# Packing the kept edges in blocks, a second group normalised in two batches, and TensorE's order to match

## The chip, the cores and the metric

One core of a Trainium2 chip runs the kernel. The metric is the device time of one execution in microseconds. The program runs on five engines beside each other: TensorE (PE in the rows; its weight loads PEld), VectorE (DVE), ScalarE (ACT), GpSimd (POOL) and SyncE (SP), which sends most transfers.

## What is computed

Two graph layers on a feature matrix `x` (1354 x 512), each followed by an addition and a layer norm, with a 0/1 adjacency matrix `adj` (1354 x 1354, about 1.2% ones, all ones on the diagonal) and 10,000 pairs of nodes:

```python
# layer 0: per head, scores only for the given pairs
q = (x[sub] @ Wq.T + bq).reshape(-1, 8, 64)
k = (x[obj] @ Wk.T + bk).reshape(-1, 8, 64)
att = ((q * k).sum(-1) / 8).T
scores = zeros((8, n, n)).at[:, sub, obj].set(att)
scores = where(adj == 0, -inf, scores)
scores = scores.at[:, di, di].set(1e-07)
x = layernorm(x + softmax(scores, 2).sum(0) / 8 @ x)
# layer 1: a symmetric, degree-normalised adjacency
s = (adj + adj.T) * 0.5 + eye(n);  d = s.sum(1) ** -0.5
x = layernorm(x + (adj @ (d[:, None] * s * d[None, :])) @ x)
```

Only a pair whose entry of `adj` is one (a kept edge) has a score that counts. With these inputs the kept edges fit in one tile of 128, so every runtime loop over tiles runs once.

## The kernel before

The 1354 rows are 11 chunks of 128 (the last has 74). All of `adj` transposed (`at`) and `adj + adj.T + 2I` (`bm`) lie in SBUF as f16; an f32 operand of a product is split into a high and a low f16 term (`terms`), so every product of chunk i with step k is two matmuls of 128 x 512, and a whole chunk is 22 of them, ending in one PSUM bank.

The order of the work, engine by engine, is written out by hand:

- **The gathers.** GpSimd sends 79 indirect gathers (L438), one for each column of the pairs, that fetch the adjacency entry of every pair into `kept`. All of them count on one semaphore, `kept_in`.
- **The first product, A·x** (L655, `together`): chunks 0 to 5 (GROUP_A) run step by step in k, then 6 to 10 (GROUP_B). ACT evacuates them into `u` (L521).
- **The first norm.** For a group, `dense_rows` on VectorE adds `u` to `x` (L921), takes statistics (L925, L929) and the variance (L934); ACT takes roots (L538); `dense_finish` makes the factors (L858 to L866); ACT normalises a row and makes its high term (`norm_and_high`, L542 and L549); VectorE makes the low term (`low_term`, L870). PARTS has two groups, rows 0 to 5 and rows 6 to 10. ACT's order is: normalise rows 0 to 2, evacuate GROUP_B, normalise 3 to 5, roots of the second group, normalise 6 to 10. SyncE stores `u` and the normalised rows of a group to memory (L398, L402), and ACT waits for all stores of `u` before it overwrites it.
- **The second product, B·X.** Chunks 0 to 4 (AHEAD) run step by step in k (L655), each k as soon as its low term is there; the others run one at a time (L631, `in_turn`): 5, 6 and 7, then the ranks, then 8, then the packing, then 9, and 10 inside loop 4. ACT evacuates each (L572) and loads the exponential's table after chunk 8 (L579).
- **The packing.** When all of `kept` is there, VectorE marks the kept pairs (L959), counts them along each partition (L960) and TensorE sums over the partitions (L693, L694). VectorE adds that base to get each edge's rank (L964), works out the number of tiles (L967), and builds a 0/1 matrix from the ranks, 16 columns of pairs at a time (`onehot`, L986, five times). TensorE multiplies it with the edges' codes, 79 matmuls of 3 columns (L703), and the result is the list of kept edges, `slots` (L995).
- **The scores.** GpSimd gathers the rows of x of the kept edges (L453), TensorE transposes them (L715), ACT copies them (L584), and TensorE forms k and q (L718, L721). Loop 2 (L1016 to L1064, TensorE L727 and L730) compares edges and takes the softmax's maximum and exponentials; loop 3 (L735, L739) sums and makes each edge's change of the output; loop 4 (L755, chunk 10, L762) turns that into changed rows.
- **The last product** (L619, L631) and the last norm follow.

## Time and profile before

| | |
|---|---|
| median of 3 runs | 331.08 us (330.75 to 332.44) |
| the profiled execution | 330.48 us, its span 328.9 us |
| mean granted TensorE clock | 0.797 |
| busy share of the span | PE 64%, PEld 27%, DVE 43%, ACT 26%, POOL 27% |

In the rows, times are us from the span's start. The granted clock is 1.00 at TensorE's 2.4 GHz level and 0.50 at its 1.2 GHz level; a 128 x 512 f16 matmul follows the one before it after 0.21 us at the first and 0.43 us at the second. Behind a row, in brackets, stand the idle time of the engine before the instruction and what ended it.

### The profile page before, as it was taken

The page shows a single profiled execution, that of the slowest core. Times are in us where ns is not written, and L with a number is a line of the kernel's source. Part 1 is how long each engine was busy: PE and PEld are TensorE (multiplying, and loading weights), DVE is VectorE, ACT ScalarE, POOL GpSimd, SP SyncE. Part 2 cuts the span into 40 slices and gives each one's busy share as a digit, 9 for nine tenths or more (in the row PEclk, how much of TensorE's full clock was granted, in tenths as well). Part 3 has the DMA queues.
Part 4 walks back from the last instruction along what each step waited for, and adds up shares of the span by engine and source line. Part 5 has one row for each costly group of instructions (what it writes and reads, how often), then busy time and mean ns, then how long its engine had stood idle before and what let it go on. Part 6 is the DMA issues. An engine that isn't in the chain of part 4 may idle for free.

```text
span 328.9 us, 3057 instructions
## 1 busy us (share of the span) xinstructions
PE 209.8 (64%) x872; PEld 88.6 (27%) x872; DVE 139.9 (43%) x329; ACT 86.0 (26%) x132; POOL 90.4 (27%) x107
## 2 busy tenths in 40 slices
PE   0086122222222499999939999894516399999992
PEld 0032000000000034444414446541213134444440
DVE  5887891000000004960863007204658553448642
ACT  4176750000000005726244313020020031214522
POOL 5777777777775000000000000201701100000000
PEclk9999655555555569999978999599555879999997
DMA  5999994000000000099145000100621073001402
GB/s 207 361 368 326 369 394 111 0 0 0 0 0 0 0 0 0 0 288 288 66 128 166 0 0 2 54 10 0 225 74 39 24 259 114 0 0 64 161 37 77
DMA packets 16074, 34.67 MB, mean 105 GB/s; under 512 B 3960, under 2 KB 4086, under 8 KB 16062
## 3 DMA queue, kind: packets, MB, share of 16 engines
q1 hardware_dynamic: 12526, 30.73, 27.6%
q0 software_dynamic: 3536, 3.79, 4.1%
q8 instruction: 5, 0.08, 0.1%
q14 instruction: 7, 0.06, 0.1%
HBM read 25.66 MB, written 8.86 MB: 105 GB/s over the span
## 4 chain that ended last, share of the span: by engine, by line
PE 59%; issue 22%; DVE 12%; ACT 3%; DMA 2%; DVEq 1%; ACTq 0%
PE ps L655 24%; PE ps L631 17%; PE ps L619 9%; PE ps L721 2%; DVE peak L815 2%; DMA xs<-in_x 2%; PE ps L746 2%; PE ps L703 1%; PE ps L730 1%; DVE xs L921 1%; DVE stats L925 1%; ACT u L521 1%; ACT xs L542 1%; ACT terms L549 1%; PE ps L718 1%
## 5 line engine op out<-in xcount | busy, mean ns | idle before, releaser
L655 PE MATMUL ps<-terms,at 128*128 (+1 forms) x242 | 69.1, 428 | 68.0 <-issue 67.7
L438 POOL DMA_INDIRECT kept<-in_adj_t,at_idx x79 | 76.6, 969 | 25.4 <-issue 23.8
L655 PEld LDWEIGHTS ps<-terms,at 128*128 (+1 forms) x242 | 24.8, 103 | 112.2 <-issue 90.8
L921 DVE SCALAR_TENSOR_TENSOR xs<-xs,ratio,u 128x512 f32<-128x512 f32 x11 | 7.5, 746 | 66.9 <-ACT u L521 66.9
L631 PE MATMUL ps<-terms,bm 128*128 128x512 f16 x132 | 32.6, 411 | 1.1 <-DVE slots L995 1.1
L619 PE MATMUL ps<-terms,at 128*128 128x512 f16 x132 | 30.3, 382 | 0.4 <-DVE terms L1178 0.4
L655 PE MATMUL ps<-terms,bm 128*128 (+1 forms) x110 | 25.9, 399 | 5.7 <-DVE terms L870 5.7
L521 ACT ACTIVATE u<-ps,scale 128x512 f32<-128x512 f32 x11 | 6.6, 693 | 87.4 <-PE ps L655 87.4
L449 POOL CAST so_i<-slots 128x2 int32 x2 | 0.4, 194 | 103.9 <-DVE slots L995 103.9
L631 PE MATMUL ps<-terms,at 128*128 128x512 f16 x110 | 23.9, 379 | 0.0
L631 PEld LDWEIGHTS ps<-terms,bm 128*128 128x128 f16 x132 | 13.7, 105 | 18.7 <-issue 5.9
L619 PEld LDWEIGHTS ps<-terms,at 128*128 128x128 f16 x132 | 12.9, 98 | 16.9 <-DVE terms L1178 1.3
L655 PEld LDWEIGHTS ps<-terms,bm 128*128 (+1 forms) x110 | 11.2, 101 | 20.3 <-issue 8.6
L870 DVE SCALAR_TENSOR_TENSOR terms<-xs,dinv_x,terms 128x512 f16<-128x512 f32 x11 | 8.1, 750 | 16.8 <-ACT terms L549 16.8
L631 PEld LDWEIGHTS ps<-terms,at 128*128 x110 | 10.8, 98 | 13.0
L603 ACT ACTIVATE terms<-u,dinv_z 128x512 f16<-128x512 f32 x11 | 7.9, 722 | 24.2 <-DVE u L1175 24.1
L1175 DVE TENSOR_TENSOR u<-u,ps 128x512 f32<-128x512 f32 x11 | 7.6, 687 | 15.4 <-PE ps L746 15.4
L608 ACT ACTIVATE xs<-xs,nmr,rstd 128x512 f32<-128x512 f32 x11 | 8.9, 813 | 15.2 <-DVE nmr L1186 15.2
L1190 DVE SCALAR_TENSOR_TENSOR xs<-ps,xs 128x512 f32<-128x512 f32 x11 | 7.4, 673 | 12.4 <-PE ps L631 8.9
L572 ACT ACTIVATE u<-ps 128x512 f32<-128x512 f32 x11 | 6.1, 602 | 22.4 <-PE ps L631 16.4
L746 PE MATMUL ps<-dz,stage 128*128 128x512 f16 x22 | 7.7, 445 | 5.6 <-DVEq L1166 5.6
L841 DVE SCALAR_TENSOR_TENSOR terms<-xs,scale,terms 128x512 f16<-128x512 f32 x11 | 8.3, 751 | 4.2 <-issue 3.6
(234 smaller groups left out, 225.6 us busy)
## 6 DMA issues: line engine op xcount, KB each, us to landing
work<-in_adj SPq DMA_DIRECT2D x6, 677.0 KB
bm<-in_adj_t SPq DMA_DIRECT2D x5, 677.0 KB
u<-in_adj_t SPq DMA_DIRECT2D x4, 677.0 KB
stage<-in_adj SPq DMA_DIRECT2D x4, 677.0 KB
u_rows<-u SPq DMA_DIRECT2D x10, 257.5 KB
x_rows<-xs SPq DMA_DIRECT2D x10, 256.0 KB
xs<-x_rows SPq DMA_DIRECT2D x10, 256.0 KB
out<-xs SPq DMA_DIRECT2D x10, 256.0 KB
```

The costliest lines, as they stand in the source:

```text
L438: pool.indirect_dma_start(out=kept[:, c:c + 1], out_offset=None, in_=adj_flat, in_offset=bass.IndirectOffsetOnAxis(ap=at_idx[:, c:c + 1], ...
L521: act.activation(u[:, i, 0:H], ps[:, bank, :], ACT.Copy, scale=scale[:, 1:2]).then_inc(ax_out, 1)
L603: act.activation(terms[:, 0, i, :], u[:, i, 0:H], ACT.Copy, scale=dinv_z[:, i:i + 1]).then_inc(zt_hi, 1)
L608: act.activation(xs[:, i, :], xs[:, i, :], ACT.Identity, scale=rstd[:, i:i + 1], bias=nmr[:, i:i + 1]).then_inc(scaled, 1)
L619: m = pe.matmul(ps[:, bank_of(i), :], matrix[:, k, i * P:(i + 1) * P], terms[:, s, k, :], start=first and s == 0, stop=last and s == 1)
L631: m = pe.matmul(ps[:, bass.ds(bank_of(i), 1), :].rearrange("p o d -> p (o d)"), matrix[:, k, bass.ts(i, P)], terms[:, s, k, :], start=(k = ...
L655: m = pe.matmul(ps[:, bank_of(i), :], matrix[:, bass.ds(k, 1), i * P:(i + 1) * P].rearrange("p o n -> p (o n)"), terms[:, s, bass.ds(k, 1) ...
L746: m = pe.matmul(ps[:, 6 + c % 2, :], bm_e[:, c * P:(c + 1) * P], dz[:, s, :], start=(s == 0), stop=(s == 1))
L841: dve.scalar_tensor_tensor(terms[:, 1, k, :], xs[:, k, :], scale[:, 0:1], terms[:, 0, k, :], ALU.mult, ALU.subtract).then_inc(x_lo, 1)
L870: dve.scalar_tensor_tensor(terms[:, 1, i, :], xs[:, i, :], dinv_x[:, i:i + 1], terms[:, 0, i, :], ALU.mult, ALU.subtract).then_inc(xt_lo, 1)
L921: dve.scalar_tensor_tensor(xs[:, i, :], xs[:, i, :], ratio[:, i:i + 1], u[:, i, 0:H], ALU.mult, ALU.add).then_inc(v_step, 1)
L1175: dve.tensor_tensor(u[:, i, 0:H], u[:, i, 0:H], ps[:, 6 + i % 2, :], ALU.add).then_inc(last_added, 1)
```

## The change

- The gathers count on six semaphores, one for each block of columns (KEPT: four blocks of 16, then 8 and 7). Marking, counting, ranking, placing and packing are done block by block. VectorE does the first four blocks (EARLY) together, then the fifth, then the last; all of it still follows its last low term in its program.
- On TensorE the ranks of four blocks stand behind B·X's first five chunks, then chunk 5, the rank of block five, the packs of four blocks, chunk 6 in two parts with the last block's rank between them, and the packs of the last two blocks. Chunk 7 stands before the scores, 8 behind them, 9 inside loop 2 and 10 inside loop 4 as before. The packs of the first tile stand outside the loop over tiles; those of later tiles stand in a conditional part that is skipped here.
- ACT normalises rows 3 to 5 ahead of GROUP_B's evacuations. The second group has two parts, rows 6 and 7, and rows 8 to 10. GROUP_B's chunks end in the order 8, 9, 10, 6, 7, in banks 6, 7, 0, 1, 2 rather than 6, 7, 3, 4, 5, and B·X starts with the chunks in banks 3 and 4.
- ACT evacuates chunks 0 to 7 before it loads the exponential's table, 8 behind the scores, 9 in loop 2.

The diff, cut to its core:

```diff
+LEFT_B = [8, 9, 10, 6, 7]
-PARTS = [(0, 6), (6, C)]
+PARTS = [(0, 6), (6, 8), (8, C)]
-BEFORE_RANKS, BEFORE_PACK, BEFORE_QK, IN_LOOP4 = 3, 1, 1, 1
+KEPT = [(0, 16), (16, 32), (32, 48), (48, 64), (64, 72), (72, EC)]
+EARLY = 4
...
         def ax_bank(i):
-            return i if i < 8 else i - 5
+            return i if i < 8 else i - 8
...
-            for c in range(EC):
-                pool.indirect_dma_start(out=kept[:, c:c + 1], out_offset=None, in_=adj_flat,
-                                        in_offset=bass.IndirectOffsetOnAxis(ap=at_idx[:, c:c + 1], axis=0)).then_inc(kept_in, 16)
+            for (lo, hi), landed_in in zip(KEPT, kept_in):
+                for c in range(lo, hi):
+                    pool.indirect_dma_start(out=kept[:, c:c + 1], out_offset=None, in_=adj_flat,
+                                            in_offset=bass.IndirectOffsetOnAxis(ap=at_idx[:, c:c + 1], axis=0)).then_inc(landed_in, 16)
...
             act.wait_ge(nmr_ready, 1)
-            for i in (0, 1, 2):
-                norm_and_high(i)
-            for i in GROUP_B:
-                ax_evacuate(i, ax_bank(i))
-            for i in (3, 4, 5):
-                norm_and_high(i)
-            roots_of(1)
-            act.wait_ge(nmr_ready, 2)
-            for i in GROUP_B:
-                norm_and_high(i)
+            for i in GROUP_A:
+                norm_and_high(i)
+            for n, i in enumerate(LEFT_B):
+                ax_evacuate(len(GROUP_A) + n, i)
+            for m in (1, 2):
+                roots_of(m)
+                act.wait_ge(nmr_ready, m + 1)
+                for i in range(*PARTS[m]):
+                    norm_and_high(i)
...
-            early = len(AHEAD) + BEFORE_RANKS + BEFORE_PACK
-            for i in range(early):
+            for i in range(8):
                 bx_evacuate(i)
             act.activation(warm[:, :], eps_c[:, :], ACT.Exp).then_inc(warmed, 1)
...
-            for i in range(early, C - IN_LOOP4):
-                bx_evacuate(i)
+            bx_evacuate(8)
             with act.Fori(0, tiles) as t:
                 act.wait_ge(l2_arg, t + 1)
                 act.activation(ex[:, 0:3 * HEADS], ex[:, 0:3 * HEADS], ACT.Exp).then_inc(l2_exp, 1)
+                with act.If(t < 1):
+                    bx_evacuate(9)
...
+            def ranks_of(b):
+                pe.wait_ge(total_in, b + 1)
+                if b:
+                    pe.matmul(ps[:, 5, b:b + 1], ones16[:, :], before16[:, b:b + 1], start=True, stop=False)
+                pe.matmul(ps[:, 5, b:b + 1], above16[:, :], total16[:, b:b + 1], start=(b == 0), stop=True).then_inc(base_done, 1)
+            def pack(b, t=0):
+                lo, hi = KEPT[b]
+                pe.wait_ge(l1_onehot, t * len(KEPT) + b + 1)
+                for c in range(lo, hi):
+                    m = pe.matmul(ps[:, 7, 0:3], onehot(lo, hi)[:, :, c - lo], code[:, c, :], start=(c == 0), stop=(c == EC - 1))
+                if hi == EC:
+                    m.then_inc(l1_packed, 1)
             pe.wait_ge(bm_ready, 3)
-            together(AHEAD, lambda i: i, bank_left_again, lambda k: pe.wait_ge(xt_lo, k + 1), bm, bx_done)
-            bx_chunks(0, BEFORE_RANKS)
-            pe.wait_ge(base_in, 1)
+            together([3, 4, 0, 1, 2], AHEAD, lambda i: i, bank_left_again, lambda k: pe.wait_ge(xt_lo, k + 1), bm, bx_done)
             pe.wait_ge(ax_out, C)
-            pe.matmul(ps[:, 5, 0:1], above16[:, :], total16[:, :], start=True, stop=True)
-            pe.matmul(ps[:, 5, 1:2], ones16[:, :], total16[:, :], start=True, stop=True).then_inc(base_done, 1)
-            bx_chunks(BEFORE_RANKS, BEFORE_PACK)
+            for b in range(EARLY):
+                ranks_of(b)
+            bx_chunk(5)
+            ranks_of(EARLY)
+            for b in range(EARLY):
+                pack(b)
+            bx_chunk(6, 0, 6)
+            last = len(KEPT) - 1
+            ranks_of(last)
+            pe.matmul(ps[:, 5, last + 1:last + 2], ones16[:, :], before16[:, last:last + 1], start=True, stop=False)
+            pe.matmul(ps[:, 5, last + 1:last + 2], ones16[:, :], total16[:, last:last + 1], start=False, stop=True).then_inc(base_done, 1)
+            bx_chunk(6, 6, C)
+            pack(EARLY)
+            pack(last)
             tiles = loop_tiles(pe)
             with pe.Fori(0, tiles) as t:
-                for c in range(EC):
...
+                with pe.If(t > 0):
+                    for b in range(len(KEPT)):
+                        pack(b, t)
             pe.wait_ge(l1_slots, tiles)
-            bx_chunks(BEFORE_RANKS + BEFORE_PACK, BEFORE_QK)
+            bx_chunk(7)
...
+            bx_chunk(8)
             with pe.Fori(0, tiles) as t:
...
                     m.then_inc(s_row, 1)
+                with pe.If(t < 1):
+                    bx_chunk(9)
...
             low_terms(0, 6)
             dense_rows(1)
             dense_finish(1)
-            low_terms(6, C)
+            dense_rows(2)
+            low_terms(6, 8)
+            dense_finish(2)
+            low_terms(8, C)
-            dve.wait_ge(kept_in, 16 * EC)
...
+            def totals(b):
+                lo, hi = KEPT[b]
+                dve.wait_ge(kept_in[b], 16 * (hi - lo))
+                main(dve.scalar_tensor_tensor(ok[:, lo:hi], kept[:, lo:hi], 1.0, ok[:, lo:hi], ALU.is_equal, ALU.mult))
+                main(dve.tensor_tensor_scan(rank[:, lo:hi], onecol[:, lo:hi], ok[:, lo:hi], 0.0, ALU.mult, ALU.add))
+                dve.tensor_copy(total16[:, b:b + 1], rank[:, hi - 1:hi]).then_inc(total_in, 1)
...
+            def ranked(b):
+                lo, hi = KEPT[b]
+                main(dve.scalar_tensor_tensor(rank[:, lo:hi], rank[:, lo:hi], base[:, b:b + 1], ok[:, lo:hi], ALU.add, ALU.mult))
+                main(dve.tensor_copy(rank16[:, lo:hi], rank[:, lo:hi]))
+            def place(b):
+                lo, hi = KEPT[b]
+                dve.tensor_tensor(onehot(lo, hi), rank16[:, lo:hi].rearrange("p (o c) -> p o c", o=1).to_broadcast([P, P, hi - lo]),
+                                  slot_cols[:, :, 0:hi - lo], ALU.is_equal).then_inc(l1_onehot, 1)
+            for b in range(EARLY):
+                totals(b)
+            dve.wait_ge(base_done, EARLY)
+            main(dve.tensor_copy(base[:, 0:EARLY], ps[:, 5, 0:EARLY]))
+            for b in range(EARLY):
+                ranked(b)
+                place(b)
+            totals(EARLY)
...
+            ranked(EARLY)
+            place(EARLY)
+            totals(last)
...
+            ranked(last)
+            place(last)
```

## Rows read from the trace of the kernel before

**Rows 1.** The page's chain that ended last, by engine, tile and line.
```profile
PE ps L655 24%; PE ps L631 17%; PE ps L619 9%; PE ps L721 2%; DVE peak L815 2%; DMA xs<-in_x 2%; PE ps L746 2%; PE ps L703 1%; PE ps L730 1%; DVE xs L921 1%; DVE stats L925 1%; ACT u L521 1%; ACT xs L542 1%; ACT terms L549 1%; PE ps L718 1%
```
**Rows 2.** The page's costliest groups: busy us, mean ns, idle before, releaser.
```profile
L438 POOL DMA_INDIRECT kept<-in_adj_t,at_idx x79 | 76.6, 969 | 25.4 <-issue 23.8
```
**Rows 3.** Windows: stretch, us, busy of PE, PEld, DVE, ACT, POOL; clock, DMA.
```profile
29.80:111.00 81.20, 17.18 (x31) 3.12 (x30) 18.11 (x36) 13.12 (x19) 57.27 (x60) 0.53 0.30 98
152.40:165.60 13.20, 13.12 (x61) 5.74 (x59) 8.46 (x20) 5.75 (x9) 0.00 (x0) 1.00 0.39 122
```
**Rows 4.** Timeline, 150 to 184 us: start, duration, engine, line, operation, count.
```profile
150.88 3.00 ACT L521 ACTIVATE u<-ps,scale 128x512 f32<-128x512 f32 x5 [8.90 <-PE ps L655]
...
159.13 0.15 DVE L908 TENSOR_TENSOR col_a<-col_a,row_a 128x5 f32<-128x5 f32 x1
...
160.22 3.40 DVE L921 SCALAR_TENSOR_TENSOR xs<-xs,ratio,u 128x512 f32<-128x512 f32 x5
163.65 3.07 DVE L925 BATCH_NORM_STATS2 stats<-xs 128x6 f32<-128x512 f32 x5
...
167.12 0.14 DVE L932 TENSOR_SCALAR one_z<-one_z 128x5 f32<-128x5 f32 x1
...
168.66 0.81 ACT L542 ACTIVATE xs<-xs,nmr,inverse 128x512 f32<-128x512 f32 x1 [0.76 <-DVEq L865]
168.75 3.05 SPq L398 DMA_DIRECT2D u_rows<-u  x6
...
170.32 0.75 DVE L870 SCALAR_TENSOR_TENSOR terms<-xs,dinv_x,terms 128x512 f16<-128x512 f32 x1 [1.75 <-ACT terms L549]
...
171.24 12.80 PE L655 MATMUL ps<-terms,bm 128*128 x50 [5.72 <-DVE terms L870]
```
**Rows 5.** The chain in order of time, 184 to 222 us: start, us, what.
```profile
184.04 14.24 PE ps L631 x66
...
203.09 4.84 PE ps L703 x79
...
208.98 6.65 PE ps L631 x22
...
217.55 3.63 PE ps L721 x8
```
**Rows 6.** Timeline of VectorE, 198 to 207 us.
```profile
198.56 0.30 DVE L964 SCALAR_TENSOR_TENSOR rank<-rank,base,ok 128x79 f32<-128x79 f32 x1
...
200.37 0.20 DVE L984 CAST rank<-rank 128x79 f16<-128x79 f32 x1 [1.13 <-issue]
200.60 5.77 DVE L986 TENSOR_TENSOR work<-rank,slot_cols 128x2048 f16<-128x2048 f16 x5
```
**Rows 7.** Short windows of TensorE: stretch, us, busy, granted clock, DMA share, GB/s.
```profile
168.00:168.50 0.50, 0.00 (x0) 0.66 0.00 0
...
174.50:175.00 0.50, 0.50 (x2) 0.51 1.09 377
...
205.50:206.00 0.50, 0.50 (x11) 0.71 0.00 0
...
229.00:230.00 1.00, 0.00 (x0) 0.80 0.00 0
```
**Rows 8.** Timeline of ACT and GpSimd, 203 to 212 us.
```profile
203.75 1.28 ACT L579 ACT_TABLE_LOAD   x1
...
211.25 0.95 POOL L453 DMA_INDIRECT gath<-in_x,so_i  x1 [0.30 <-issue]
```
**Rows 9.** The view of line 453: from issue to landing, four gathers.
```profile
DMA to landing us min/median/max: 3.3/3.7/4.4
```
**Rows 10.** Timeline of TensorE, 230 to 242 us.
```profile
230.59 1.22 PE L727 MATMUL ps<-work,ones 128*128 128x256 f32 x2 [4.72 <-DVE work L1029]
231.73 3.78 PE L730 MATMUL ps<-work,ones 128*128 128x512 f32 x4
...
241.06 0.80 PE L735 MATMUL ps<-work,ones 128*128 128x128 f32 x2 [5.55 <-DVE work L1071]
```

More of the change, by code:

```diff
@@ L94, in build, with onehot @@
         dz = sb("dz", [P, 2, H], f16)
-        onehot = work[:, :].rearrange("p (b s c) -> p b s c", s=P, c=BLOCK)
+        def onehot(lo, hi):
+            return work[:, lo * P:hi * P].rearrange("p (s c) -> p s c", s=P)
         words = work[:, :].bitcast(f32)
@@ L237, in build @@
         idx_ready = sem("idx_ready")
-        kept_in = sem("kept_in")
+        kept_in = [sem(f"kept_in{b}") for b in range(len(KEPT))]
         peak_found = sem("peak_found")
@@ L598, in _ @@
                 with act.If(t < 1):
-                    for i in range(C - IN_LOOP4, C):
-                        bx_evacuate(i)
+                    bx_evacuate(10)
             for i in range(C):
@@ L645, in _, with together @@
             pe.transpose(ps[:, 7, 0:P], peak[:, 0:1].to_broadcast([P, P]), ident[:, :]).then_inc(peak_row, 1)
-            def together(chunks, bank_of, bank_free, ready, matrix, done, read=None):
+            def together(chunks, after, bank_of, bank_free, ready, matrix, done, read=None):
                 def step(k, first, last):
                     ready(k)
-                    for i in chunks:
+                    for i in chunks if first else after:
                         if first:
@@ L673, in bank_left @@
                     pe.wait_ge(ax_out, ax_bank(i) + 1)
-            together(GROUP_B, ax_bank, bank_left, lambda k: None, at, ax_done, ax_read)
+            together(GROUP_B, LEFT_B, ax_bank, bank_left, lambda k: None, at, ax_done, ax_read)
             def bank_left_again(i):
-                if i >= 3:
-                    pe.wait_ge(ax_out, i + 6)
-            def bx_chunks(first, n):
-                for i in BESIDE[first:first + n]:
-                    in_turn(i, i + 1, lambda i: pe.wait_ge(bx_out, i - 4), lambda i: i % 5, bm, bx_done)
+                pe.wait_ge(ax_out, len(GROUP_A) if i >= 3 else len(GROUP_A) + 1 + i)
@@ new lines, in bx_chunk @@
+            def bx_chunk(i, lo=0, hi=C):
+                if lo == 0:
+                    pe.wait_ge(bx_out, i - 4)
+                for k in range(lo, hi):
+                    for s in range(2):
+                        m = pe.matmul(ps[:, i % 5, :], bm[:, k, i * P:(i + 1) * P], terms[:, s, k, :],
+                                      start=(k == 0 and s == 0), stop=(k == C - 1 and s == 1))
+                if hi == C:
+                    m.then_inc(bx_done, 1)
+            def ranks_of(b):
[3 more added lines that the diff above has]
+                pe.matmul(ps[:, 5, b:b + 1], above16[:, :], total16[:, b:b + 1], start=(b == 0), stop=True).then_inc(base_done, 1)
@@ L757, in _ @@
                 with pe.If(t < 1):
[L758 removed]
+                    bx_chunk(10)
                 with pe.Fori(0, tiles) as o:
@@ new lines, in _ @@
+            last = len(KEPT) - 1
+            main(dve.memset(before16[:, 0:1], 0.0))
+            for b in range(EARLY):
[6 more added lines that the diff above has]
+            totals(EARLY)
+            dve.wait_ge(base_done, EARLY + 1)
+            main(dve.tensor_copy(base[:, EARLY:EARLY + 1], ps[:, 5, EARLY:EARLY + 1]))
@@ L967, in _ @@
+            ranked(EARLY)
+            place(EARLY)
+            totals(last)
+            dve.wait_ge(base_done, last + 2)
+            main(dve.tensor_copy(base[:, last:last + 2], ps[:, 5, last:last + 2]))
+            ranked(last)
+            place(last)
+            main(dve.tensor_scalar(count_i[:, 0:1], base[:, last + 1:last + 2], 1.0, float(P - 1), ALU.max, ALU.add))
             dve.tensor_scalar(tiles_i[:, :], count_i[:, 0:1], 7, None, ALU.logical_shift_right).then_inc(tiles_ready, 1)
@@ L982, in _ @@
                 step = Steps(dve, l1_step, t * PACK_STEPS)
-                step(dve.tensor_copy(rank16[:, 0:EC], rank[:, :]))
-                for b in range(ECP // BLOCK):
-                    dve.tensor_tensor(onehot[:, b, :, :],
-                                      rank16[:, b * BLOCK:(b + 1) * BLOCK].rearrange("p (o c) -> p o c", o=1).to_broadcast([P, P, BLOCK]),
-                                      slot_cols[:, :, :], ALU.is_equal).then_inc(l1_onehot, 1)
+                with dve.If(t > 0):
+                    dve.tensor_copy(rank16[:, 0:EC], rank[:, :]).then_inc(l1_ranked, 1)
+                    dve.wait_ge(l1_ranked, t)
+                    for b in range(len(KEPT)):
+                        place(b)
                 dve.wait_ge(l1_packed, t + 1)
```

35 lines of the change are left out of this document (14 added, 21 removed).

## The prediction

> **What bounds the kernel now.** I read the chain that ended last first: TensorE's matrix lines (L655, L631, L619) and TensorE issue time hold most of the span, so the question for every edit is whether TensorE waits less [rows 1]. Then I read TensorE stage by stage. From 29.8 to 111 us it issues 31 recorded matmuls in 81 us, while GpSimd sends the 79 gathers of `kept` at 0.97 us each with 0.30 us between them [rows 2, 3]. Nothing in that stretch is edited, and VectorE takes its first step on `kept` after 171 us in either kernel, so "beside the gathers" saves nothing by itself. After 152 us there are four places where TensorE waits or runs at half clock, and the diff touches all four: the 5.72 us gap inside product B·X [rows 4], the packing of the edges, 4.84 us at the head of the chain to the scores [rows 5], the one B·X chunk between packing and scores, 6.65 us instead of 4.75 [rows 5], and the score rows of loop 2, which find the clock at half [rows 7, 10].
>
> **Second group in two batches.** Now: the evacuations of rows 6 to 10 run from 150.88 to 153.88 (0.60 each), ACT having been idle 8.9 us before; then it normalises rows 3 to 5, and VectorE's low terms of those rows hold it until 159.13. From there: 1.09 us of small operations, five sums (0.68 each), statistics and aggregation (3.47, 0.69 a row), 1.54 us to the first normalisation, 1.66 to the low term, 0.75 for it: 171.07 [rows 4]. TensorE's steps k = 0 to 5 had ended at 165.5, so it idles until 171.24, the clock falls at 168.3, and the next 3.8 us run at half rate [rows 3, 4, 7]. Full rate is 0.215 us a matmul (13.12 for 61) [rows 3].
>
> After: ACT does rows 3 to 5 in its idle 8.9 us, so VectorE is free before the evacuations end. Row 7 is evacuated last, at 153.88. Its sum ends at 154.7, two rows of statistics at 156.1, normalisation of row 6 starts at 157.65, VectorE is free at 157.55. But `dense_rows(2)` stands ahead of the low terms of 6 and 7: 1.09 + 3 x 0.68 + 3 x 0.69 + 0.5 = 5.75, to 163.3. Low terms at 164.1 and 164.8; `dense_finish(2)` to 165.4; normalisation of row 8 then takes 1.66 + 0.75 to its low term, 168.0, and rows 9 and 10 follow at most 1.7 apart. TensorE reaches k = 6 at 165.5, k = 7 at 167.7, k = 8 at 169.8: margins of 1.4, 2.9 and 1.8 us. So no gap, no fall of the clock: the 50 matmuls take 10.75 and end at 176.2 instead of 184.04. **Gain 7.8**; if VectorE is 1.5 us later than this, about 7.7; the bank order alone gains nothing I can find, since TensorE crosses from the first product to this one without a gap now. On SP's queue the stores of `u` for rows 8 to 10 now stand behind the stores of x1 rows 6 and 7, and ACT may not overwrite `u` before they land. They are issued from 165.4 at about 0.5 us each (3.05 for 6) [rows 4]; ACT needs them at 174.4, so 6 us are left for the landing. Free, unless landing takes longer than that.
>
> **Packing in blocks.** Now: from 184.04 three chunks (14.24 for 66), ranks, the fourth chunk, and 79 pack matmuls (4.84) to 207.93: 23.9 us [rows 5]. After: VectorE is done with the low terms at 171.05. `totals` is four small operations; small ones cost 0.15 to 0.30 [rows 4, 6], with their hand-over about 0.2: 0.8 a block, 3.3 for four, done at 174.4, before TensorE comes at 176.2 (at 0.34 each: 176.5, 0.3 late). Ranks of four blocks, seven matmuls at 0.06: 176.65. Chunk 5: 4.75, to 181.4. Beside it VectorE copies the base (0.2), then per block two small operations (0.42) and one placement of 2048 columns (5.77 / 5 = 1.15) [rows 6]: 6.3, and `totals(4)` 0.6, to 183.9. So TensorE, whose next matmul waits for that total, **idles 2.5 us** (2.4 to 3.3): a new wait. Then 64 packs at 0.061: 188.0. The clock fell 2.6 us into the pack before [rows 7]; idle and packs together last 6.6 us here, so the next 12 matmuls (chunk 6, k = 0 to 5) run mostly at half clock: 4.4 rather than 2.6, to 192.4. Ranks 0.3; the other 10 matmuls 2.15, under which VectorE ranks and places the last 7 columns (at most 1.6); 15 packs 0.9: 195.8. That is 19.6 us for 23.9. **Gain 4.3** (3.4 with the upper bounds, 6.2 if the clock holds).
>
> **Chunk 7 in the gap before the scores.** Two chunks fewer have run before packing ends, so chunk 7 stands where chunk 9 stood, behind `l1_slots`, 1.05 us after the last pack [rows 5]. Chunk 6 ended 2.0 us before; the clock fell 2.6 and 2.8 us after full work stopped [rows 4, 7], so I take full clock: 4.75 rather than 6.65. Then two other things are late. The second gather of x is issued 2.3 us after chunk 9's start and lands 3.3 to 4.4 later, 5.6 to 6.7 after it [rows 5, 8, 9]; chunk 9 ended at 6.65. And ACT: its evacuation of chunk 7 (0.60) and the exponential's table with its dummy (1.28 [rows 8] and some 0.2) now come behind chunk 7, ahead of the transposed gathers; before, ACT had done this by 205.2, while TensorE packed. With chunk 7 ending 4.8 after its start, ACT is free 6.9 to 7.9 after it (the 1.0 is the read of the tile count, for which VectorE stood 1.13 us [rows 6]; here it may hide under the load) and the first copy ends 0.6 later: L721 starts 7.6 to 8.6 after chunk 7's start; before, 217.55 - 208.98 = 8.57 [rows 5]. **Gain 0.5** (0 to 1.0). With chunk 7 at half clock ACT is free 1.9 later: a loss of 0.9 to 1.9.
>
> **Chunks 8 and 9 under loop 2.** L727 starts at 230.59 after TensorE has been idle for 4.72 us [rows 10]; chunk 8 (4.75) fills that idle time almost exactly. It keeps the clock up: at 229 to 230 it now falls [rows 7]. L727 (1.22) and L730 (3.78) then take half, as L721 shows for the same matmul at full clock (3.63 for 8 against 3.78 for 4) [rows 5, 10]. L727's gain is hidden under VectorE's own work, L730's is not: **1.9**. Chunk 9 follows, ends 4.75 later, and L735 waits for VectorE 5.5 us after L730 in either case [rows 10], so it fits by about 0.7; L735 (0.80) at full clock gives 0.4, the next small product some 0.3. **Gain 2.6** (1.0 if chunk 9 starts 1.6 late, 2.9 at best). ACT's evacuations of 8 and 9 fall where it has nothing else until the exponential and the last root. Chunk 10 and everything behind it: zero; TensorE still idles for several us before it, so it keeps its half-clock start.
>
> **The sum.** 7.8 + 4.3 + 0.5 + 2.6 = 15.2. The profiled execution took 330.48 (span 328.9), 0.6 under the median of the runs: 330.48 - 15.2 = 315.3, or 315.9 on the median; I say 316.
>
> **The rivals.**
> (1) The clock falls before chunk 7 and the table load decides. For: packs don't hold the clock, and 2.0 us is close to 2.6. Price: gain 0.5 becomes a loss of 1.4 or so, with up to 0.7 of the other upper bounds: 318 to 318.5.
> (2) A taken jump. TensorE's pack body (79 weight loads, 79 matmuls) stands a second time behind `If(t > 0)` and is jumped over; if the sequencer must fetch the target, it stalls. Rows bound it from zero (L655's loops jump back without a gap: 61 matmuls in 13.2 us) to the nearest unexplained stalls, those of 29.8 to 111 us, 64 us over 31 matmuls or 2.1 each [rows 3]. Two such, less the 1.05 that `l1_slots` hides, is 3.1, and chunk 7 then starts cold, 1.9 more: 320 to 321. (The Trainium skill, "Runtime: NRT & Kernel Launch", section "Instruction fetch mechanics", says that prefetch is sequential and that a taken branch to outside the loaded pages must wait for a DMA. No run here shows a forward jump of this length on the path; by that rule this rival happens if the skipped body straddles those pages.)
> (3) The batches don't do what they are for: VectorE's `dense_rows(2)` ahead of the low terms makes them later than 165.5 by enough to bring back gap and fall. It decides from 1.4 us; at worst 5.7 + 2.1 return: 323.7.
> (4) Slower: the gathers themselves. Each now adds to one of six semaphores. If that made a gather 0.25 us longer (1.52 instead of 1.27, from [rows 2]), the slow stretch would end 19.8 us later, less the 8% of its matmul work that is done meanwhile: +18, 334. It decides from 0.23 us. Against: no instruction is added to the queue of gathers, only the address they count on.
>
> **How the numbers follow.** Forecast 0.62 (313 to 317.5), rival 1 0.17, rival 2 0.08, rival 3 0.05, rival 4 0.04, better than 312.5 0.04. The range takes in the forecast's bounds (best: clock holds in the packs 1.9, 0.5 from ACT, 0.3: 313) and rivals 1 and 2: 312.5 to 321. Faster by over 0.5% (1.65 us, about what a measurement of this kernel can tell from no change): all but rival 4 and a share of surprises, 0.93; within it 0.03; slower 0.04.
>
> **What would show it.** Right: no idle time on L655 for L870 and B·X's first five chunks ending near 176; a wait of 2 to 3 us of TensorE for the fifth total; half clock for the first half of chunk 6; chunk 7 in 4.75 us, with L721 waiting for ACT's copy; L730 in 1.9 us; L735 waiting for L1071 as before. Wrong: an idle stretch of TensorE between the last pack and chunk 7 well over 1.1 us (rival 2), the stretch of gathers ending after 115 us (rival 4), or low terms of rows 6 and 7 after 165.5 (rival 3).

## The result and the profile after

| | before | after |
|---|---|---|
| median of 10 runs each | 331.63 us (330.62 to 332.85) | 315.91 us (314.65 to 317.14) |
| ratio, 95% interval | | 0.9527 [0.9505, 0.9549] |
| the profiled execution, its span | 330.48, 328.9 us | 316.45, 314.9 us |
| mean granted clock | 0.797 | 0.816 |

Ratios and intervals here and below leave out executions over 1.5% above the fastest of their kernel, which concerns the version with late gathers alone: of it 299.64 and 301.43 us count, and not the profiled 304.22.

The spans differ by 14.0 us. The two traces, cut at the same points of the work (before: line numbers of before; starts and ends from the timeline and the chain):

| stage | before | after | gain | forecast |
|---|---|---|---|---|
| start to the first matmul of B·X | 152.41 | 153.43 | -1.0 | 0 |
| B·X, first five chunks | 31.6 | 23.9 | 7.7 | 7.8 |
| to the read of the packed edges (L990, now L1063) | 23.9 | 19.1 | 4.8 | 4.3 |
| to the first score matmul (L721, now L753) | 9.60 | 8.66 | 0.9 | 0.5 |
| to L1006, now L1079 | 8.36 | 8.41 | 0 | 0 |
| loops 2 and 3 (to L1125, now L1198) | 22.8 | 20.6 | 2.2 | 2.6 |
| the rest | 80.2 | 80.9 | -0.7 | 0 |

Timeline of TensorE after, 150 to 206 us; it answers to [rows 4, 5]:

```profile
153.43 23.91 PE L661 MATMUL ps<-terms,bm 128*128 128x512 f16 x110
...
177.35 4.91 PE L693 MATMUL ps<-terms,bm 128*128 128x512 f16 x22
184.87 0.18 PE L702 MATMUL ps<-before,ones 128*128 128x1 f16 x1 [2.62 <-DVE total L1002]
...
184.94 4.10 PE L710 MATMUL ps<-code,work 128*128 128x3 f16 x64
188.90 4.33 PE L693 MATMUL ps<-terms,bm 128*128 128x512 f16 x12
...
193.18 2.32 PE L693 MATMUL ps<-terms,bm 128*128 128x512 f16 x10
195.33 0.98 PE L710 MATMUL ps<-code,work 128*128 128x3 f16 x15
197.46 4.91 PE L693 MATMUL ps<-terms,bm 128*128 128x512 f16 x22 [1.14 <-DVE slots L1068]
```

The first row is one block of 110 matmuls without the gap of 5.72 us that stood in it before. The second thing to see is the bracket at 184.87: a wait that the change adds, and behind it 12 matmuls that take 4.33 us where ten at full clock take 2.32. Chunk 7 then has full clock.

Timelines of ACT and VectorE after: ACT around the second group and around the table load, and VectorE's first low terms of that group.

```profile
151.90 3.00 ACT L529 ACTIVATE u<-ps,scale 128x512 f32<-128x512 f32 x5 [4.34 <-PE ps L661]
...
164.81 1.41 DVE L905 SCALAR_TENSOR_TENSOR terms<-xs,dinv_x,terms 128x512 f16<-128x512 f32 x2
...
202.40 0.60 ACT L579 ACTIVATE u<-ps 128x512 f32<-128x512 f32 x1 [6.28 <-PE ps L693]
203.02 1.28 ACT L585 ACT_TABLE_LOAD   x1
...
204.42 1.06 ACT L590 ACTIVATE gath_t<-ps 128x512 f32<-128x512 f32 x2
```

ACT's idle time ahead of the evacuations has shrunk from 8.90 [rows 4] to 4.34 us, since rows 3 to 5 are normalised in it. The low terms of rows 6 and 7 are done at 166.2, just before TensorE comes to the first of them, 60 matmuls of 0.216 us behind 153.43, at 166.4. Around chunk 7 ACT's row of evacuation, table and copy decides when the score matmuls start, at 205.06.

Timeline of TensorE after, 212 to 246 us; it answers to [rows 10]:

```profile
213.27 4.91 PE L693 MATMUL ps<-terms,bm 128*128 128x512 f16 x22
218.47 0.70 PE L760 MATMUL ps<-work,ones 128*128 128x256 f32 x2 [0.28 <-DVE work L1102]
219.60 1.98 PE L763 MATMUL ps<-work,ones 128*128 128x512 f32 x4 [0.44 <-DVE work L1103]
221.43 4.91 PE L693 MATMUL ps<-terms,bm 128*128 128x512 f16 x22
227.14 0.49 PE L770 MATMUL ps<-work,ones 128*128 128x128 f32 x2 [0.81 <-DVE work L1144]
...
235.16 7.27 PE L693 MATMUL ps<-terms,bm 128*128 128x512 f16 x22
```

Chunk 8 fills what were 4.72 us of idle time, and L763 takes 1.98 where it took 3.78. The last row is chunk 10, which still starts at half clock.

The stretch of the gathers is as it was [rows 2, 3]. The windows view after:

```profile
30.80:112.00 81.20, 17.44 (x30) 3.23 (x31) 17.30 (x34) 12.37 (x19) 56.23 (x59) 0.51 0.29 96
```

### The profile page after: what moved, and what is told of

It is laid out like the page before. It is cut to its first block, busy times and chain, and to the rows that moved or that the text cites. A ratio compares the mean times of both kernels' runs of the same rounds, so it can differ in the third digit from the quotient of the medians.

```text
span 314.9 us, 3138 instructions
## 1 busy us (share of the span) xinstructions
PE 206.1 (65%) x883; PEld 87.3 (28%) x883; DVE 146.8 (47%) x379; ACT 86.2 (27%) x133; POOL 90.3 (29%) x107
## 4 chain that ended last, share of the span: by engine, by line
PE 59%; issue 28%; DVE 9%; ACT 1%; DVEq 1%; POOL 1%; ACTq 0%; POOLq 0%
PE ps L661 29%; PE ps L625 9%; PE ps L637 8%; PE ps L693 5%; PE ps L753 2%; DVE work L1016 2%; PE ps L781 2%; PE ps L710 1%; PE ps L763 1%; ACT xs L614 1%; DVE work L1122 0%; DVE m_new L1124 0%; DVE work L1103 0%; PE ps L750 0%; DVE rank L1010 0%
## 5 line engine op out<-in xcount | busy, mean ns | idle before, releaser
L446 POOL DMA_INDIRECT kept<-in_adj_t,at_idx x79 | 76.3, 966 | 25.3 <-issue 23.8
L693 PE MATMUL ps<-terms,bm 128*128 128x512 f16 x132 | 33.5, 415 | 1.1 <-DVE slots L1068 1.1
L661 PE MATMUL ps<-terms,bm 128*128 (+1 forms) x110 | 23.9, 379 | 0.0
L637 PE MATMUL ps<-terms,at 128*128 128x512 f16 x110 | 23.9, 379 | 0.0
L1248 DVE TENSOR_TENSOR u<-u,ps 128x512 f32<-128x512 f32 x11 | 7.6, 687 | 15.7 <-PE ps L781 15.7
L916 DVE TENSOR_TENSOR bm<-bm,at 128x1408 f16<-128x1408 f16 x11 | 9.1, 888 | 4.2 <-remote 3.0
```

The costliest lines, as they stand in the source:

```text
L446: pool.indirect_dma_start(out=kept[:, c:c + 1], out_offset=None, in_=adj_flat, in_offset=bass.IndirectOffsetOnAxis(ap=at_idx[:, c:c + 1], ...
L637: m = pe.matmul(ps[:, bass.ds(bank_of(i), 1), :].rearrange("p o d -> p (o d)"), matrix[:, k, bass.ts(i, P)], terms[:, s, k, :], start=(k = ...
L661: m = pe.matmul(ps[:, bank_of(i), :], matrix[:, bass.ds(k, 1), i * P:(i + 1) * P].rearrange("p o n -> p (o n)"), terms[:, s, bass.ds(k, 1) ...
L693: m = pe.matmul(ps[:, i % 5, :], bm[:, k, i * P:(i + 1) * P], terms[:, s, k, :], start=(k == 0 and s == 0), stop=(k == C - 1 and s == 1))
L916: dve.tensor_tensor(bm[:, r, :], bm[:, r, :], at[:, r, :], ALU.add).then_inc(v_step, 1)
L1248: dve.tensor_tensor(u[:, i, 0:H], u[:, i, 0:H], ps[:, 6 + i % 2, :], ALU.add).then_inc(last_added, 1)
```

## The experiments

Ratios are to the kernel before, run beside each on the same chip.

### What the two batches are worth

One batch for the second group, ACT's new order kept:

```diff
-PARTS = [(0, 6), (6, 8), (8, C)]
+PARTS = [(0, 6), (6, C)]
...
-            dense_rows(2)
-            low_terms(6, 8)
-            dense_finish(2)
-            low_terms(8, C)
+            low_terms(6, C)
```

> The changed kernel with its second group in one batch again (rows 6 to 10), ACT's new order kept, the sums in the order in which the rows are evacuated. Theory A (ACT's order closes the gap inside B·X, the batches add nothing): low term of row 6 at about 9 us after B·X starts, still ahead of the 13 us at which TensorE asks for it; no gap, time 315.9 within 0.7. Theory B (the two batches close it): the gap of 5.7 us and 2.1 us at half clock come back, 323.7.

Two batches, ACT's old order:

```diff
-            for i in GROUP_A:
+            for i in (0, 1, 2):
                 norm_and_high(i)
             for n, i in enumerate(LEFT_B):
                 ax_evacuate(len(GROUP_A) + n, i)
+            for i in (3, 4, 5):
+                norm_and_high(i)
```

> The changed kernel with two batches, but ACT normalises rows 3 to 5 behind the evacuations of the second group, as before. Theory A: VectorE is held by the low terms of rows 3 to 5, and the gap is back: idle 5 to 6 us at k = 6, then half clock, 323.6 (323 to 325). Theory B: two batches are enough, 316 to 318.

And the kernel before with ACT's new order as its only edit:

```diff
-            for i in (0, 1, 2):
+            for i in GROUP_A:
                 norm_and_high(i)
             for i in GROUP_B:
                 ax_evacuate(i, ax_bank(i))
-            for i in (3, 4, 5):
-                norm_and_high(i)
```

> The kernel before with one edit: ACT normalises rows 3 to 5 ahead of the evacuations of the second group. Theory A: this alone takes the gap away, 331.6 - 7.7 = 323.9 (323.2 to 324.6), B·X's first five chunks in 23.8 us instead of 31.6. Theory B: no change, 331.6, or a part of the gap.

| | median, us | ratio |
|---|---|---|
| one batch | 314.90 (314.03 to 315.31) | 0.9497 [0.9460, 0.9535] |
| two batches, ACT's old order | 324.19 (322.64 to 325.72) | 0.9771 [0.9725, 0.9817] |
| before with ACT's new order alone | 323.83 (322.73 to 324.18) | 0.9769 [0.9727, 0.9810] |

TensorE's timeline with one batch has the same unbroken block, and the same wait for the fifth total:

```profile
152.63 23.91 PE L661 MATMUL ps<-terms,bm 128*128 128x512 f16 x110
...
184.07 0.19 PE L702 MATMUL ps<-before,ones 128*128 128x1 f16 x1 [2.62 <-DVE total L999]
```

The low term of row 6 is even earlier than with two batches. VectorE's timeline with one batch:

```profile
162.04 0.75 DVE L905 SCALAR_TENSOR_TENSOR terms<-xs,dinv_x,terms 128x512 f16<-128x512 f32 x1 [1.76 <-ACT terms L557]
```

It is done at 162.8, and TensorE asks for it at 165.6 (60 matmuls behind 152.63): 2.8 us to spare, where two batches leave 0.8, because there the sums and statistics of rows 8 to 10 (`dense_rows(2)`) stand ahead of it.

With ACT's old order the chain in order of time goes through ACT and VectorE into the broken second part again:

```profile
151.18 3.00 ACT u L529 x5
...
171.78 13.85 PE ps L663 x50
```

So the gap is closed by moving three normalisations ahead of five evacuations. That edit alone takes 7.6 us (331.39 to 323.83; 6.3 to 9.0 by the interval) off the old kernel, about half of the whole gain. The two batches add nothing that these runs can tell, as theory A has it; 314.90 is 1.0 below after, a little more than the 0.7 that theory A allowed.

### Chunk 8 under loop 2

Chunk 8 put right behind chunk 7, ahead of the scores:

```diff
             bx_chunk(7)
+            bx_chunk(8)
...
-            bx_chunk(8)
             with pe.Fori(0, tiles) as t:
```

> The changed kernel with chunk 8 run right behind chunk 7, ahead of the scores, so that TensorE is idle before loop 2 as it was before the change. Theory C (chunk 8 under loop 2 is worth its own time and the clock that it keeps up): 4.25 us for the chunk on the path (4.9 less 0.65 by which ACT's table load is then hidden), L763 3.7 us instead of 2.0, chunk 9 at half clock and late by about 1.2: 323 to 324. Theory D (only the chunk's own time counts): L763 stays at 2.0 us, 320.2.

Measured: 320.99 us (319.93 to 321.45), ratio 0.9682 [0.9641, 0.9723]. TensorE's timeline:

```profile
222.60 1.22 PE L760 MATMUL ps<-work,ones 128*128 128x256 f32 x2 [5.03 <-DVE work L1102]
223.74 3.31 PE L763 MATMUL ps<-work,ones 128*128 128x512 f32 x4
226.88 4.91 PE L693 MATMUL ps<-terms,bm 128*128 128x512 f16 x22
```

The idle time is back (5.03 us) and L760 and L763 are slow again, but L763 takes 3.31 and not 3.78, and chunk 9 behind it runs at full clock. The result lies between the two theories. 5.1 us are lost against after (320.99 - 315.91): 1.3 us of them in L763 (3.31 - 1.98), most of the rest by chunk 8 on the path (the first score matmul starts 11.5 us behind chunk 7's start, in place of 7.60). Placing the chunk under the loop is worth more for the hidden chunk than for the clock.

### The new wait in the packing

One batch, and all six totals and ranks ahead of chunk 5, so that no total stands between TensorE and its packs (VectorE's part of the edit, all six totals together, is left out here):

```diff
+            for b in range(len(KEPT)):
+                ranks_of(b)
...
             bx_chunk(5)
             for b in range(EARLY):
                 pack(b)
-            bx_chunk(6, 0, 6)
-            ranks_of(last)
-            bx_chunk(6, 6, C)
+            bx_chunk(6)
```

> The one-batch version with the totals of all six blocks, and the ranks of all six, ahead of chunk 5; packs and chunk 6 in the order of the changed kernel, chunk 6 whole. Theory E (TensorE's wait for the fifth total is a matter of VectorE's order only): the wait of 2.6 us behind chunk 5 goes, the placements (1.6 us a block, from 0.2 us after the ranks) stay ahead of the packs, 314.9 - 2.6 = 312.3 (311.5 to 313). Theory F (VectorE as a whole is the bound there, so the wait moves to the placements): 314.9.

Measured: 311.93 us (311.42 to 312.77), ratio 0.9377 [0.9349, 0.9406]. TensorE's timeline:

```profile
176.90 4.91 PE L693 MATMUL ps<-terms,bm 128*128 128x512 f16 x22
181.64 4.06 PE L710 MATMUL ps<-code,work 128*128 128x3 f16 x64
185.56 4.91 PE L693 MATMUL ps<-terms,bm 128*128 128x512 f16 x22
```

No wait, and in this trace chunk 6 runs at full clock behind 64 packs: the windows of the packs and of chunk 6 show a granted clock of 1.00 (181.7 to 185.5, 185.6 to 190.3), where after, with 2.62 us of idle time ahead of the packs, shows 0.54 for the packs and 0.61 for the 12 matmuls behind them.

That full work up to the packs is enough to keep the clock is not shown, and other traces speak against it. Two later versions run the same chunk 5, 64 packs and chunk 6 without a wait between them, and chunk 6 takes 6.18 and 6.60 us (paced and late gathers, below) in place of 4.91. TensorE's timeline with paced gathers:

```profile
182.74 4.06 PE L714 MATMUL ps<-code,work 128*128 128x3 f16 x64
186.67 6.18 PE L697 MATMUL ps<-terms,bm 128*128 128x512 f16 x22
```

There the clock fell 3.1 us into the packs, with late gathers as the packs ended, and in the kernel before 2.6 us into packs that also followed full work [rows 5, 7]. So the wait's 2.6 us are won by this edit; the 1.3 to 1.7 us of clock in chunk 6 are won in one trace and not in others, and what decides it these runs don't tell.

On the same version, with the packs spread further (two blocks, half of chunk 6, three blocks, the other half, the last block) and ACT's table load put ahead of chunk 7's evacuation:

```diff
-            for b in range(EARLY):
-                pack(b)
-            bx_chunk(6)
-            pack(EARLY)
+            pack(0)
+            pack(1)
+            bx_chunk(6, 0, 6)
+            pack(2)
+            pack(3)
+            pack(4)
+            bx_chunk(6, 6, C)
             pack(last)
...
-            for i in range(8):
+            for i in range(7):
                 bx_evacuate(i)
...
+            bx_evacuate(7)
             bx_evacuate(8)
```

> The version before this one, with the packs spread between chunk 5 and the two halves of chunk 6 (32, 40 and 7 packs), so that no run of packs is longer than 2.5 us, and with ACT loading the exponential's table after chunk 6 and evacuating chunk 7 behind the scores. Theory E: the clock stays at full through the packs, 1.7 us of chunk 6 at half clock go as well, and 0.5 us of ACT's table load: 310.1 (309.3 to 311). Theory G (the clock falls all the same, because packs count as nothing): 311.8 to 312.3.

Measured: 311.98 us (311.18 to 313.96), ratio 0.9387 [0.9342, 0.9432]: no further gain. The time is theory G's, but not for its reason: the windows of the first packs and of chunk 6's first half show 1.00 (183.4 to 185.3, 185.4 to 188.0). The trace without this edit had kept the clock as well, so what the spreading is worth where the clock would have fallen is not tested. With the table out of the way the gather's landing and the transposes come last. From the ranks to the first score matmul it is 23.4 us without this edit (176.57 to 199.99) and 23.1 with it (178.32 to 201.38).

### The 81 us of the gathers

Nothing above touches the largest stretch of both kernels. First, whether TensorE's own loop is slow: the loops over k written out, all addresses constant.

```diff
-                with pe.Fori(1, C - 1) as k:
+                for k in range(1, C - 1):
                     step(k, False, False)
```

> The changed kernel with the three loops over k of the first product and of B·X's first five chunks written out, so that no matmul has an address from a register. It bears on the 81 us in which TensorE issues a matmul every 2.1 to 2.9 us beside the gathers. Theory J (what is slow beside the gathers is the register work between the matmuls of the loop): the first product runs at its own rate behind the adjacency, and all up to the ranks moves ahead until the gathers bound it: 250 to 265. Theory K (the gathers slow whatever TensorE issues): 316.

Measured: 316.04 us (315.98 to 316.94), ratio 0.9492 [0.9466, 0.9517]. As theory K has it, the windows view has the same stretch:

```profile
30.80:112.00 81.20, 17.47 (x30) 3.11 (x30) 17.03 (x34) 12.02 (x19) 56.26 (x59) 0.51 0.28 94
```

Then with 16 of the 79 gathers sent and the other entries set to zero, so that 63 of 79 columns of pairs are left out of the scores:

```diff
-            for (lo, hi), landed_in in zip(KEPT, kept_in):
+            for (lo, hi), landed_in in list(zip(KEPT, kept_in))[:1]:
```

> The changed kernel with only the first 16 of the 79 gathers; the other entries are zero, so 63 of 79 columns of pairs are left out of the scores and the output is not the reference's. Theory L (the gathers cause the slow stretch): the first product ends at 45 to 55 us instead of 128, and the whole at 235 to 245. Theory M (the loop or the transfers of the adjacency cause it): the slow stretch stays, 316.

Measured: 235.06 us (one run), span 233.5. TensorE's timeline has no slow stretch at all:

```profile
17.64 52.62 PE L661 MATMUL ps<-terms,at 128*128 128x512 f16 x236 [2.38 <-issue]
```

So it is the gathers (theory L). Next, whether it is a long queue of them: groups of 8, each sent only when the group two ahead of it has landed, so that 16 at most are on their way (on the version with all totals first).

```diff
+            for g, (lo, hi) in enumerate(FETCH):
+                if g >= 2:
+                    pool.wait_ge(kept_in[g - 2], 16 * 8)
```

> The totals-first version with one edit: the gathers of the adjacency entries count in groups of 8, and GpSimd sends a group only when the group two ahead of it has landed, so that at most 16 gathers are under way. The first 16 gathers alone left TensorE at its own rate, and the slow stretch began after some 20 had been sent. Theory N (a backlog of gathers slows the other engines): the slow stretch goes, the first product ends at 45 to 60 us, and the whole is bounded by the gathers' own end: 235 to 265. Theory O (every gather under way slows the others, however many wait): the slow stretch lasts as long as before or longer, 312 to 330.

Measured: 313.10 us (311.49 to 313.74), ratio 0.9424 [0.9376, 0.9472]; without the waits 311.93. GpSimd never stood waiting for a landing (its idle time is 23.8 us over 78 gathers, as in after), the slow stretch began where it did and ended at 116:

```profile
29.95 0.38 PE L665 MATMUL ps<-terms,at 128*128 x1 [0.33 <-issue]
32.72 0.58 PE L665 MATMUL ps<-terms,at 128*128 x1 [2.40 <-issue]
...
116.15 29.09 PE L665 MATMUL ps<-terms,at 128*128 x123 [0.79 <-issue]
```

Theory N falls for a long queue of unlanded gathers: at the start of each group the group two ahead had landed without a wait, so at most the eight between them were on their way. A queue of up to eight this run could not show. Then the last 63 gathers sent only behind chunks 0 to 5 of the first product:

```diff
+                if lo == 16:
+                    pool.wait_ge(ax_done, len(GROUP_A))
                 for c in range(lo, hi):
```

> The version with all totals and ranks ahead of chunk 5, whose second to sixth blocks of gathers (63 of 79) are sent only when the first product's chunks 0 to 5 have ended, near 60 us if the first 16 gathers alone leave TensorE its pace (as with 16 gathers alone: 242 matmuls of the first product in 53.9 us). Theory P: the gathers slow whatever TensorE does beside them, so the 81 us of slow running come to lie on chunks 6 to 10 and the first norm instead, and last as long as the gathers are sent, from 60 us to about 60 + 63 x 1.25 = 139 us; the time stays within 300 to 320 us. Theory Q: it takes something of the first product's stage as well (its operands, loads or loop), and what stands behind chunk 5 runs at its own pace: the second product's chunks are then over near 95 us as with 16 gathers, the totals wait for the last gather at about 142 us, and the time is 235 plus the 45 us of that wait, 265 to 290 us.

Measured: 302.82 us (299.64 to 304.94), ratio 0.9066 [0.8995, 0.9137]. Windows of this kernel, then TensorE's and GpSimd's timelines:

```profile
30.00:60.00 30.00, 30.00 (x140) 13.59 (x139) 26.57 (x61) 21.71 (x34) 8.33 (x9) 1.00 0.72 263
...
90.00:110.00 20.00, 4.10 (x7) 0.73 (x7) 0.75 (x1) 1.43 (x2) 15.18 (x16) 0.50 0.05 14
```

```profile
54.62 8.37 PE L663 MATMUL ps<-terms,at 128*128 x38
63.68 0.38 PE L663 MATMUL ps<-terms,at 128*128 x1 [0.69 <-issue]
66.57 0.38 PE L663 MATMUL ps<-terms,at 128*128 x1 [2.51 <-issue]
...
138.12 5.77 PE L663 MATMUL ps<-terms,at 128*128 x16 [0.82 <-issue]
```

```profile
49.23 0.94 POOL L448 DMA_INDIRECT kept<-in_adj_t,at_idx  x1 [24.52 <-PE ps L663]
...
128.78 0.95 POOL L448 DMA_INDIRECT kept<-in_adj_t,at_idx  x1 [0.30 <-issue]
```

The slow stretch moved with the gathers: TensorE is at full pace from 30 to 60 us, where it crawled before, and crawls from 63 to 138. Theory P holds. Two numbers stand out. The slowness began 14 us after the gathers were resumed, not with the first, and ended 9 us behind the last. From first gather to end that is 88.9 us for 63 gathers, 1.41 us each; in the version with all totals first 109.7 us for 79, 1.39 each. They are sent 1.28 us apart in the mean. That suggested something that takes a gather in 1.4 us at most and falls behind.

The test: a write of 512 zeros a partition behind every gather, and a wait for it (again on the version with all totals first).

```diff
                     pool.indirect_dma_start(...).then_inc(landed_in, 16)
+                    pool.memset(gath_u[:, 0:512], 0.0).then_inc(rested, 1)
+                    pool.wait_ge(rested, c + 1)
```

> The version with all totals and ranks ahead of chunk 5, in which GpSimd writes 512 zeros in each partition into an idle buffer after every gather and waits for that write, so that a gather is sent about every 2 us in place of every 1.25 us, and the last of 79 is sent near 165 us in place of 105. Theory R: what slows the engines is that gathers are sent faster than something behind them takes them (in the version with late gathers the slow stretch of 63 gathers began 14 us after they were resumed and ended 9 us behind the last one, 1.4 us a gather). At 2 us apart nothing builds up: the first product's chunks run at their own pace from the start, as with 16 gathers alone (second product's chunks over near 97 us), and the totals wait for the last gather, at about 168 us, as they did near 172 us in the version with all totals first: 298 to 308 us, with no slow stretch. Theory S: each gather on its way holds the engines up whatever lies between two of them; then the slow stretch lasts from about 30 us to about 170 us, TensorE gets through more matmuls in it, and the time is the same or above: 311 to 345 us.

Measured: 288.63 us (287.96 to 290.52), ratio 0.8688 [0.8651, 0.8724]. TensorE's and GpSimd's timelines:

```profile
18.16 55.04 PE L664 MATMUL ps<-terms,at 128*128 128x512 f16 x242 [2.77 <-DVE terms L876]
73.04 23.91 PE L664 MATMUL ps<-terms,bm 128*128 128x512 f16 x110
...
124.94 0.18 PE L705 MATMUL ps<-before,ones 128*128 128x1 f16 x1 [27.89 <-DVE total L999]
...
151.45 0.19 PE L705 MATMUL ps<-before,ones 128*128 128x1 f16 x1 [12.17 <-DVE total L999]
```

```profile
59.75 0.95 POOL L447 DMA_INDIRECT kept<-in_adj_t,at_idx  x1 [0.27 <-POOL gath_u L449]
61.52 0.95 POOL L447 DMA_INDIRECT kept<-in_adj_t,at_idx  x1 [0.27 <-POOL gath_u L449]
...
148.36 0.95 POOL L447 DMA_INDIRECT kept<-in_adj_t,at_idx  x1 [0.27 <-POOL gath_u L449]
```

All 79 gathers are sent, 1.77 us apart, and there is no slow stretch: from its start to that of the next product the first takes 54.9 us, against 53.8 with 16 gathers. Theory S falls and theory R fits, though the write and its wait also give GpSimd a rest, which this run can't tell from the slower pace. The time is below its 298 to 308, because the spacing came out at 1.84 us in the mean ((148.36 - 4.72) / 78) and not 2: the last gather was sent 17 us earlier than reckoned. TensorE now waits 54 us for the gathers' totals. The last run takes some of that back: a shorter write, and chunks 5 and 6 into the wait.

```diff
+            bx_chunk(5)
+            bx_chunk(6)
             for b in range(len(KEPT)):
                 ranks_of(b)
...
-                    pool.memset(gath_u[:, 0:512], 0.0).then_inc(rested, 1)
+                    pool.memset(gath_u[:, 0:192], 0.0).then_inc(rested, 1)
```

> As the run with spaced gathers, but with 192 zeros written behind each gather in place of 512, so that a gather is sent every 1.5 us or a little more in place of 1.77 (mean 1.84 with 512 zeros), and with chunks 5 and 6 of the second product ahead of the ranks, where TensorE waited 54 us in all for the gathers of blocks four to six. If gathers 1.5 us apart are still taken as fast as they are sent (the slow stretches of two versions give at most 1.39 and 1.41 us for one, stretch over gathers), there is no slow stretch: the last gather is sent near 125 us in place of 148 and has landed near 127; VectorE then places six blocks in 9.2 us with TensorE's packs just behind it, so that slots are there near 139 us in place of 171. 32 us less than 288.6: 254 to 260 us. If 1.5 us is too close, the slow stretch is back from some point on, and the time is 270 to 300 us.

Measured: **261.78 us** (260.62 to 262.52), ratio 0.7884 [0.7846, 0.7923], 2 us above the expected range and far below both kernels. TensorE's and GpSimd's timelines:

```profile
17.76 54.65 PE L664 MATMUL ps<-terms,at 128*128 128x512 f16 x242 [2.54 <-DVE terms L874]
...
95.98 9.66 PE L696 MATMUL ps<-terms,bm 128*128 128x512 f16 x44
...
129.44 0.18 PE L705 MATMUL ps<-before,ones 128*128 128x1 f16 x1 [10.22 <-DVE total L997]
...
141.38 6.79 PE L696 MATMUL ps<-terms,bm 128*128 128x512 f16 x22 [2.15 <-DVE slots L1053]
```

```profile
6.43 0.96 POOL L447 DMA_INDIRECT kept<-in_adj_t,at_idx  x1 [0.27 <-POOL gath_u L449]
7.93 0.95 POOL L447 DMA_INDIRECT kept<-in_adj_t,at_idx  x1 [0.27 <-POOL gath_u L449]
...
126.35 0.95 POOL L447 DMA_INDIRECT kept<-in_adj_t,at_idx  x1 [0.27 <-POOL gath_u L449]
```

At 1.50 us apart (1.56 in the mean) there is still no slow stretch. The last total is there 22 us earlier than with 512 zeros, and the packs follow VectorE's placing. Behind the 2 us above the range stand a last gather at 126.4 and not 125, and chunk 7 in 6.79 us, not all of it at full clock: the window of the packs ahead of it, 131 to 139 us, with its idle times, shows 0.50.

## Why the prediction was right, and where it was not

The forecast was 316.0 and the median is 315.91. Its terms are less exact than that: they miss by 0.1 to 0.5 each, and what it put at zero cost 1.7. In the two traces the gains add up to 14.0 for the 15.2 forecast, while the medians differ by 15.7, as the profiled execution of before was one of its faster ones and that of after one of its slower ones. That forecast and median agree to 0.1 is luck.

- **"Second group in two batches", 7.8.** The size held (7.7): rows 3 to 5 in ACT's idle time, the low terms ahead of TensorE's demand. The margin at k = 6 was about 0.8 us (low term at 165.6, demand at 166.4) rather than 1.4. But the name on the term was wrong. With one batch the time is the same, with more margin, and ACT's order alone gives the 7.6. The working had the right cause, ACT's idle 8.9 us, and never asked what a single batch would do with it.
- **"Packing in blocks", 4.3, measured 4.8.** The new wait was there (2.62 for the 2.5 forecast), and so was half clock for the first half of chunk 6 (4.19 in the chain for 4.4). The mis-sized terms are the two groups of ranks, which were put at 0.45 and 0.3: their matmuls of one column stand 0.02 to 0.03 us apart, 0.18 and 0.11 for the groups.
- **"Chunk 7 in the gap before the scores", 0.5, measured 0.9.** Full clock held (window 197.40 to 202.30: 1.00), and ACT's table load decided when the scores start. The read of the tile count hid wholly under the load, the better of the two bounds: L753 starts 7.60 us behind chunk 7, the low end of 7.6 to 8.6.
- **"Chunks 8 and 9 under loop 2", 2.6, measured 2.25.** All three products gained, each a little less than forecast: L763 1.7 for 1.9 (2.00 after 3.71 in the chain), L770 0.3 for 0.4, L774 0.2 for 0.3. Chunk 9 fitted, with 0.81 us to spare.
- **"Chunk 10 and everything behind it: zero" failed**, by 0.7. TensorE stood idle 5.46 us before it, as before, but its first matmuls had less clock: 0.66 granted in 235.40 to 242.00, against 0.73 over the same work before, 7.27 us for 6.7; and the first 12 matmuls of the last product took 3.42 for 3.08. The other zero, the stretch up to B·X, cost 1.0 in the profiled execution. In three later versions B·X started at 152.6 to 154.6 without any edit in that stretch, so I take it for its spread; in after the full pace behind the gathers comes back at 115.70, in before at 114.31.

The rivals: low terms in time (3); no longer gathers, 0.966 us in the mean for 0.969 [rows 2] (4). The table load decided, but without the fall of the clock that made rival 1 a loss. Rival 2, the jump over the second pack body, didn't show: between the last pack and chunk 7 TensorE idled 1.14 us, put down to `slots`, where it was 1.05 [rows 5]. The Trainium skill, "Runtime: NRT & Kernel Launch", section "Instruction fetch mechanics", has a taken branch to outside the loaded pages wait for a DMA; this jump shows no such wait, and whether its target was loaded no run here tells.

## What to carry to other kernels

When a gap on one engine has two edits aimed at it, work out each alone: here three normalisations moved into another engine's idle time did all that the restructured batches were meant to do. A step that needs a total on the way should have it before the engine's full work ends: the wait costs its own length (2.6 us here), and in after half clock for the packs and the first half of chunk 6 behind it. And the largest row of the profile deserves an experiment even when the change doesn't touch it: 20 us came from rearranging the second half (331.6 to 311.9), 50 more from sending the gathers 1.5 us apart and filling the wait for them (to 261.8).

## What the runs showed of the hardware that I had not expected

- **A run of small indirect gathers slows other engines.** 79 gathers of one element for each of 128 partitions, sent every 1.25 us, bring TensorE to one matmul in 2.7 us in the mean (2.1 to 3.5 in after) from about the 20th gather (the 12th after a rest of 24 us) until 9 to 13 us behind the last. VectorE stalls too, for 3.5 and 4.5 us between operations of 0.17 us in after (62.51 and 67.42), and ACT for 26.6 us between the two activations of one row with late gathers (up to 130.44). In every trace with the slow stretch the starts of TensorE's matmuls in it lie close to whole multiples of 0.70 us apart (1.4 to 4.9, mostly 2.8), with the loop written out too. Twice that step is the 1.4 us a gather; whether the two are related was not tried. DMA traffic isn't the reason that shows: 14 GB/s in the window from 90 to 110 us of the version with late gathers. At 1.50 and 1.77 us apart the same 79 gathers cost TensorE's first product about 1 us (54.5 and 54.9 us for 53.8 with 16 gathers); those 1.77 us apart took 2.3 to 2.5 us from issue to landing, where the view has it. Two things stay open. The spacing was made by a write that GpSimd waits for, so a slower pace and a rest of GpSimd are not told apart; and what it is that falls behind between 1.25 and 1.50 us, and why TensorE and VectorE wait for it, was not tried.
- **Packs of three columns behind full work kept the clock in one trace and lost it in others.** 64 of them in 4 us kept a granted clock of 1.00, for themselves and for chunk 6 behind them, with all totals first. In the same order of TensorE's work the clock fell 3.1 us into the packs with paced gathers, and as they ended with late gathers; in the kernel before it fell 2.6 us into 79 of them. Behind 2.62 us of idle time, in after, they show 0.54. One trace is not enough to call a clock held.
